# Attention values with V's features stationary and the softmax division once per batch, in a four-layer kernel on one Trainium2 core

## The chip, the cores and the metric

The kernel runs on one core of one Trainium2 chip. The metric is the device time of one execution in microseconds; the kernel before took 3045.8 us in the median of 3 runs.

## The reference

32 sequences of 256 tokens with 128 features, in float32, pass through four residual layers: an attention with 16 heads of 64, an attention with 4 heads followed by a mixture of 8 experts with 2 chosen and one shared, a one-head attention with a composite score, and a second mixture of 8 experts. The change touches the first layer alone:

```python
x = _rmsnorm(tokens, norm_w)
q = x @ Wq
k, v = jnp.split(x @ Wkv, 2, axis=-1)
q, k, v = (split(q), split(k), split(v))              # [b, 16, 256, 64]
q, k = _head_rmsnorm(q, q_gamma), _head_rmsnorm(k, k_gamma)
sim = jnp.einsum('bhid,bhjd->bhij', q, k)
sim = jnp.tanh(sim / 50.0) * 50.0 * 64 ** (-0.5)
attn = jax.nn.softmax(sim, axis=-1)
out = jnp.einsum('bhij,bhjd->bhid', attn, v)
return out.transpose(0, 2, 1, 3).reshape(b, n, 1024) @ Wo
```

The logits are bounded by the clamp, so the kernel takes exp without a maximum and divides by the sum of the exponentials at the end.

## The kernel before, in words

The 8192 tokens are cut into 16 units of 512 tokens, two sequences ("batches") each. Two streams of work are woven into each other on every engine. Steps that begin with `a_` are the first attention, of the unit that is one ahead (two with a `+`); the steps `f_`, `m_:0`, `l_` and `m_:1` are the second attention, the first mixture (9 experts with the shared one), the third attention and the second mixture (8 experts of two halves, 16 `m_up` steps) of the present unit. So one pass through the loop holds both batches of the first attention of unit i+1 and the other three layers of unit i: batch 0 beside `f_` and mixture 0, batch 1 beside `l_` and mixture 1.

The order of the work is written out by hand in `PE_ORDER`, `ACT_ORDER` and `DVE_ORDER` (lines 92 to 136); GpSimd (POOL) walks through `DVE_ORDER` too and does only the steps that it has. `passes` (line 422) runs a first pass with the `a_` steps alone, then the steady passes, and a last one without `a_` steps. Each engine works its list strictly in order, and semaphores (`Signal`) join the engines. `warm` (line 758) is two matmuls of 512 columns whose result nobody reads; 22 such steps stand in each steady pass. SP loads a batch of tokens when `a_out` has added the previous ones (line 445) and stores a unit after its last expert.

One batch of the first attention: `a_norm`, `a_centre`, `a_turn` (line 511) normalise and transpose; `a_qk` (524) and `a_v` (535) project; `a_scale` and `a_pairs` (543) normalise q and k per head and transpose them, so that `qT` and `kT` hold two heads of 64 features per 128 partitions. Then for each of 8 pairs of heads g: `a_scores` (563) makes 4 matmuls, keys on the PSUM partitions and the 256 queries along the free axis, ScalarE takes tanh (821) and exp (813) into one of three buffers `pT`, and `a_values` (578) makes 8 matmuls with 128x128 of `pT` stationary and 128 columns of V moving: V carries a column of ones after each head's 64 features, so that each result holds the queries on partitions, 64 features and the softmax sum. All 8 write the one bank `A_OUT`. VectorE takes the reciprocal of the 4 sums and multiplies into `ao` (985, 986). After 8 pairs `a_turn_out` (593) transposes `ao` in two steps of 8 transposes per batch, ScalarE and VectorE copy one half each into `aoT` (832, 993), and `a_out` (603) multiplies by Wo in 16 matmuls.

A mixture: `m_turn_x` (622) transposes the normalised tokens, `m_router` scores the experts, and each `m_up` (735) makes a gate and a value product of three matmuls each (`split_mm`, 502: high and low parts), ScalarE takes tanh of the gate (911), VectorE makes the gated product and the hidden values (1184, 1190), `m_down` (744) multiplies back and VectorE adds the result to `xr` (1205). The next `m_up` waits until the gate bank has been read.

Of the kernel before, what the change touches and what calls it, by code (L numbers as in the profile page):

```python
# [71 lines left out]
def pieces(a, b, vector, count):  # L72
# [20 lines left out]
    a_qk:0,0,0 a_qk:0,0,1 f_turn_x a_qk:0,1,0 f_project a_qk:0,1,1 f_scores:0 f_scores:1 warm:0,0 warm:0,3 a_v:0  # L93
    warm:0,1 f_turn:0 f_turn:1 a_v:1 f_scores:2 warm:0,4 f_scores:3 f_values:0 a_pairs:0,0,0 f_turn:2 f_turn:3
    a_pairs:0,0,1 f_values:1 a_pairs:0,1,0 warm:3,0 warm:3,2 f_out a_pairs:0,1,1 warm:3,3 warm:3,4 warm:3,1
    a_scores:0 a_scores:1 a_scores:2 m_turn_x:0 warm:3,6 a_values:0 m_router:0 a_scores:3 m_up:0,0 a_values:1
    a_scores:4 a_values:2 m_up:0,1 a_scores:5 m_down:0,0 m_up:0,2 a_values:3 a_scores:6 m_down:0,1 m_up:0,3
# [5 lines left out]
    a_scores:8 a_scores:9 warm:2,0 a_scores:10 m_turn_x:1 a_values:8 a_scores:11 m_router:1 a_values:9 m_up:1,0
    a_scores:12 m_up:1,1 a_values:10 m_up:1,2 m_down:1,0 m_up:1,3 a_scores:13 m_up:1,4 a_values:11 m_up:1,5
    m_down:1,1 m_up:1,6 a_scores:14 a_values:12 m_up:1,7 m_down:1,2 m_up:1,8 a_scores:15 a_values:13 m_up:1,9
    m_down:1,3 m_up:1,10 a_values:14 m_up:1,11 m_down:1,4 m_up:1,12 m_down:1,5 m_up:1,13 a_values:15 m_up:1,14
# [6 lines left out]
    m_top_a:0 m_up:0,0 a_scores:3 m_top_b:0 m_up:0,1 a_scores:4 a_scores:5 m_up:0,2 a_scores:6 m_up:0,3 m_up:0,4
    a_scores:7 a_values:6 m_up:0,5 m_up:0,6 m_up:0,7 m_up:0,8 a_turn_out:0 a_turn_out:1 a_qk:1,0,0 a_qk:1,0,1
    a_qk:1,1,0 l_project a_qk:1,1,1 l_scores:0 a_v:2 l_scores:1 a_v:3 l_exp:0 a_pairs:1,0,0 l_exp:1
    a_pairs:1,0,1 l_values:0 l_turn:1 l_values:1 a_scores:8 a_scores:9 a_scores:10 m_up:1,0 a_scores:11 m_up:1,1
    m_top_b:1 m_up:1,2 m_up:1,3 a_scores:12 m_up:1,4 m_up:1,5 a_scores:13 m_up:1,6 m_up:1,7 a_scores:14 m_up:1,8
# [5 lines left out]
    f_turn_x a_qk:0,0,0 a_qk:0,0,1 f_project a_qk:0,1,0 f_scores:0 f_scores:1 a_scale:0,0,0 a_qk:0,1,1 f_turn:0  # L123
    a_scale:0,0,1 f_turn:1 a_scale:0,1,0 f_scores:2 f_scores:3 f_values:0 f_turn:2 f_turn:3 a_scale:0,1,1
    f_values:1 a_pairs:0,1,0 f_out a_pairs:0,1,1 f_norm f_centre a_norm:1 m_turn_x:0 a_values:0 m_router:0
    m_top_a:0 m_top_b:0 m_up:0,0 a_values:1 a_values:2 m_top_c:0 m_up:0,1 m_down:0,0 m_up:0,2 m_down:0,1
    a_values:3 m_up:0,3 m_down:0,2 m_up:0,4 a_values:4 a_centre:1 m_down:0,3 m_up:0,5 a_values:5 m_down:0,4
    m_up:0,6 m_down:0,5 m_up:0,7 a_values:6 m_down:0,6 m_up:0,8 a_values:7 m_down:0,7 a_turn:1 a_turn_out:0
    a_turn_out:1 m_down:0,8 l_norm l_centre a_out:0 l_turn_x a_qk:1,0,0 a_qk:1,0,1 a_qk:1,1,0 l_project
    a_scale:1,0,0 a_scale:1,0,1 a_qk:1,1,1 l_theta:0 l_theta:1 a_scale:1,1,0 l_turn:0 a_scale:1,1,1  # L130
    a_pairs:1,1,0 l_values:1 l_out a_pairs:1,1,1 l_norm2 l_centre2 m_turn_x:1 a_values:8 m_router:1 m_top_a:1
    m_up:1,0 a_values:9 m_top_b:1 m_up:1,1 m_top_c:1 a_values:10 m_up:1,2 m_down:1,0 m_up:1,3 m_up:1,4 m_up:1,5
# [1167 lines left out]
```

## Time and profile before

| what | us |
|---|---|
| median of 3 runs (lowest, highest) | 3045.8 (3045.78, 3048.3) |
| the profiled execution, its device time | 3043.77 |
| its span in the trace | 3042.0 |
| PE busy | 2919.0 (96%) |
| DVE busy | 2172.6 (71%) |
| ACT busy | 1449.9 (48%) |
| POOL busy | 487.1 (16%) |

PE is TensorE, DVE VectorE, ACT ScalarE, POOL GpSimd. A float32 matmul appears as two records of 128x128 or 256 columns; records overlap in the pipeline, so what a step costs on PE is read from its start to the start of the next step, and not from the duration that the row states. In a timeline each row gives start, duration, engine, line, operation, tiles, shapes and count. In the windows each row gives the stretch, its length and, for PE, PEld (weight loads), DVE, ACT and POOL, the busy us and the instructions, then TensorE's granted clock as a share of full speed, the DMA share and GB/s.

### The profile page before, as it was taken

The numbers are of one execution on the slowest core, as the hardware profiler recorded it, in microseconds if no ns is written. First come the engines' busy times: TensorE is split into PE (matmuls) and PEld (weight loads), VectorE is DVE, ScalarE is ACT, GpSimd is POOL, SyncE is SP. The second block draws the span as 40 slices with busy tenths as digits, with TensorE's granted clock in tenths as the row PEclk, the third lists the DMA queues.
The fourth block names the chain that finished last, engine by engine and source line by source line (L and its number), as shares of the span: only waits on it lengthen the run. The fifth ranks groups of instructions, "written<-read, shape, count | busy, mean of one in ns | idle before, by whom it ended". The sixth has DMA issues, their size and how long they took to land.

```text
span 3042.0 us, 50846 instructions
## 1 busy us (share of the span) xinstructions
PE 2919.0 (96%) x20128; PEld 2436.2 (80%) x20128; DVE 2172.6 (71%) x5559; ACT 1449.9 (48%) x2369; POOL 487.1 (16%) x246
## 2 busy tenths in 40 slices
PE   5899999999999999999999999999999999999977
PEld 4688888887888888888887888888888887888855
DVE  5477777767777677777767777677777767777665
ACT  3455554445445355454445545355454445545322
POOL 1212111101111012111111111012111111111000
PEclk9999999999999999999999999999999999999979
DMA  2000000000000000000000000000000000000000
GB/s 104 4 1 3 6 3 6 3 1 6 3 6 3 6 1 3 6 3 6 3 1 6 3 6 3 6 1 3 6 3 6 3 1 6 3 6 1 5 1 4
DMA packets 19404, 19.28 MB, mean 6 GB/s; under 512 B 1120, under 2 KB 17888, under 8 KB 19040
## 3 DMA queue, kind: packets, MB, share of 16 engines
q1 hardware_dynamic: 19168, 16.03, 1.6%
q8 instruction: 160, 2.62, 0.4%
q14 instruction: 76, 0.62, 0.1%
HBM read 11.84 MB, written 4.19 MB: 5 GB/s over the span
## 4 chain that ended last, share of the span: by engine, by line
PE 73%; DVE 16%; POOL 5%; ACT 3%; issue 3%; DMA 0%; SPq 0%; POOLq 0%; DVEq 0%; ACTq 0%
PE PS L508 24%; PE PS L589 16%; PE PS L754 11%; PE PS L574 8%; POOL rn L480 3%; PE PS L609 2%; PE PS L673 2%; PE PS L651 2%; PE PS L560 2%; ACT arena L844 2%; PE PS L660 2%; POOL prs L485 1%; PE PS L627 1%; DVE arena L977 1%; DVE ss L964 1%
## 5 line engine op out<-in xcount | busy, mean ns | idle before, releaser
L911 ACT ACTIVATE arena<-PS 128x512 f32<-128x512 f32 x400 | 238.7, 597 | 773.7 <-PE PS L508 773.7
L589 PEld LDWEIGHTS PS<-vx,pT 128*128 128x128 f32 x4096 | 488.1, 192 | 39.6 <-issue 20.9
L589 PE MATMUL PS<-vx,pT 128*128 128x128 f32 x4096 | 505.9, 276 | 5.7 <-DVE arena L986 3.3
L1184 DVE SCALAR_TENSOR_TENSOR arena<-arena,PS 128x512 f32<-128x512 f32 x400 | 274.0, 685 | 271.3 <-ACT arena L911 269.5
L754 PEld LDWEIGHTS PS<-WF,arena 128*128 128x128 f32 x3200 | 385.4, 192 | 42.8 <-issue 33.7
L754 PE MATMUL PS<-WF,arena 128*128 128x128 f32 x3200 | 410.6, 278 | 3.3 <-DVE xr L1205 1.7
L480 POOL TENSOR_TENSOR rn<-ss,half_neg 128x16 f32<-128x16 f32 x128 | 372.0, 2932 | 167.3 <-DVE ss L965 167.3
L508 PE MATMUL PS<-xTh,WH 128*128 128x512 f32 x864 | 379.5, 439 | 7.5 <-DVE arena L1184 6.7
L485 POOL TENSOR_TENSOR prs<-parg,half_neg 128x8 f32<-128x8 f32 (+1 forms) x64 | 74.5, 1164 | 1855.7 <-DVE parg L1070 961.6
L821 ACT ACTIVATE pT<-PS 128x1024 f32<-128x1024 f32 x256 | 258.4, 1022 | 189.4 <-PE PS L574 189.4
L508 PE MATMUL PS<-xTl,WH 128*128 128x512 f32 x864 | 344.5, 399 | 0.0
L1205 DVE SCALAR_TENSOR_TENSOR xr<-PS,comb,xr 128x128 f32<-128x128 f32 x1024 | 287.2, 343 | 78.3 <-PE PS L754 78.3
L508 PE MATMUL PS<-xTh,WL 128*128 128x512 f32 x864 | 342.8, 397 | 0.0
L574 PE MATMUL PS<-arena 64*128 64x256 f32 x2048 | 284.1, 402 | 14.6 <-DVE arena L977 10.8
L1190 DVE TENSOR_TENSOR arena<-arena,PS 128x512 f32<-128x512 f32 x400 | 274.7, 687 | 13.8
L813 ACT ACTIVATE pT<-pT 128x1024 f32<-128x1024 f32 x256 | 268.9, 1057 | 0.0
L574 PEld LDWEIGHTS PS<-arena 64*128 64x128 f32 x2048 | 186.4, 188 | 88.7 <-issue 56.2
L791 ACT ACTIVATE arena<-PS 128x512 f32<-128x512 f32 x256 | 146.1, 593 | 173.9 <-PE PS L508 167.3
L761 PE MATMUL PS<-WH 128*128 128x512 f32 x704 | 216.8, 420 | 0.0
L508 PEld LDWEIGHTS PS<-xTh,WH 128*128 128x128 f32 x864 | 165.2, 191 | 50.4 <-DVE arena L1184 21.1
L508 PEld LDWEIGHTS PS<-xTl,WH 128*128 128x128 f32 x864 | 163.7, 189 | 42.9 <-DVE xTl L1012 4.1
L508 PEld LDWEIGHTS PS<-xTh,WL 128*128 128x128 f32 x864 | 165.4, 191 | 19.9
(149 smaller groups left out, 4537.9 us busy)
## 6 DMA issues: line engine op xcount, KB each, us to landing
xin<-in_x SPq DMA_DIRECT2D x32, 128.0 KB, 2.1
out_x<-xr SPq DMA_DIRECT2D x16, 256.0 KB, 2.3
arena<-in_wr SPq DMA_DIRECT2D x7, 512.0 KB, 6.0
WF<-in_wf SPq DMA_DIRECT2D x1, 2240.0 KB, 14.3
arena<-in_wr SPq DMA_DIRECT2D x2, 578.0 KB, 7.0
arena<-in_wr SPq DMA_DIRECT2D x1, 196.0 KB, 7.4
arena<-in_wr SPq DMA_DIRECT2D x1, 144.0 KB, 5.8
VEC<-in_vec SPq DMA_DIRECT2D x1, 128.0 KB, 3.4
```

What stands on the lines that cost most here:

```text
L480: pool.tensor_tensor(rn[:, t, heads], ss[:, t, heads], half_neg[:, 0:H], ALU.pow).then_inc(rn_ready.sem, 1)
L508: last = pe.matmul(dst, stationary, moving, start=w_part is wh and x_part is xh, stop=x_part is xl)
L574: last = pe.matmul(bank(2 * s + e)[:, kc * SEQ:kc * SEQ + SEQ], kT[rows, j, kc * P:kc * P + P], qT[rows, j, :], start=True, stop=True)
L589: last = pe.matmul(bank(A_OUT)[:, c0:c0 + P], pT[:, g % 3, e, kc, qc * P:qc * P + P], vx_flat[:, v0:v0 + P], start=(kc == 0), stop=(kc == 1))
L754: last = pe.matmul(bank(B_ONE)[:, t * P:t * P + P], hid[:, s % 4, t * P:t * P + P], WF[:, m.down_col(s):m.down_col(s) + D], start=(j == 0) ...
L761: pe.matmul(bank((A_OUT, SHARED, B_TWO, B_TWO)[where]), WH[:, 0:P], WH[:, 0:512], start=True, stop=True)
L813: act.activation(v, v, ACT.Exp, scale=CLAMP * DH ** -0.5).then_inc(p_ready.sem, 1)
L821: act.activation(pT[:, g % 3].rearrange("p a b c -> p (a b c)"), banks(2 * (g % 2), 2), ACT.Tanh, scale=DH / CLAMP).then_inc(tanh_done.sem, 1)
L911: act.activation(th[:, s % 2, :], bank(B_TWO), ACT.Tanh, scale=0.5).then_inc(m.th_ready.sem, 1)
L1184: dve.scalar_tensor_tensor(gated[:, s % 2, :], th[:, s % 2, :], 1.0, bank(B_TWO), ALU.add, ALU.mult)\
L1190: dve.tensor_tensor(hid[:, s % 4, :], gated[:, s % 2, :], bank(B_TWO + 1), ALU.mult)\
L1205: last = dve.scalar_tensor_tensor(xr[:, t, :], y[:, t * P:t * P + P], comb[:, t, c:c + 1], xr[:, t, :], ALU.mult, ALU.add)
```

## The change

`a_values` now keeps V stationary, 128 keys by 64 features, and moves the 256 queries of `pT`. The two heads of a pair write partitions 0 to 63 and 64 to 127 of the same PSUM columns; it is 4 matmuls in place of 8, and the result has the features on partitions, as `a_out` needs it. The ones column, `ao`, `a_turn_out` and the per-pair reciprocal and product go. In their place:

- `a_keep` on ScalarE copies each pair's raw result (128x256) from PSUM into `aoT`; the next `a_values` and `a_turn` wait for it.
- `a_add` on POOL adds the two key halves of `pT` for each pair (128x512) into `key_sums`; the tanh that reuses that `pT` buffer waits for it.
- `a_sums` on PE, once per batch: 16 matmuls against a 0/1 matrix `pick` (128x32 stationary, 256 columns moving), on four strips of 32 output columns, sum over the keys. VectorE takes one reciprocal of 128x256.
- `a_share` on PE, once per batch: 8 matmuls on strips of 32 rows spread the reciprocals to the 64 features of each head, into four banks. VectorE multiplies `aoT` by them in place, four products of 128x512; `a_out` takes its matmuls in the order of these strips and waits strip by strip.

All three orders are rewritten. `warm` steps per steady pass go from 22 to 16: the 9 beside `f_` become 7, one in mixture 0 goes, and the 12 beside `l_` become 9. Setup writes `pick` and `spread` on VectorE. The start of the weights' preparation on VectorE is tied to the `a_values` places in `DVE_ORDER` of the first pass, which stand earlier now.

```diff
 PE_ORDER = """
...
-    m_down:0,5 m_up:0,7 m_down:0,6 m_up:0,8 a_values:7 m_down:0,7 a_turn:1 a_turn_out:0 a_turn_out:1 m_down:0,8
-    a_out:0 a_qk:1,0,0 l_turn_x a_qk:1,0,1 warm:1,1 a_qk:1,1,0 l_project a_qk:1,1,1 l_scores:0 l_scores:1
...
-    a_turn:0+ a_turn_out:2 a_turn_out:3 m_down:1,6 m_up:1,15 a_out:1 m_down:1,7
...
+    warm:3,0 warm:3,3 a_scores:2 m_turn_x:0 a_values:0 m_router:0 m_up:0,0 a_scores:3 a_values:1 a_scores:4
...
+    m_up:0,7 a_values:7 m_down:0,6 a_turn:1 a_sums:0 m_up:0,8 m_down:0,7 a_share:0 m_down:0,8 a_out:0 a_qk:1,0,0
+    a_qk:1,0,1 l_turn_x warm:1,1 a_qk:1,1,0 l_project a_qk:1,1,1 a_v:2 l_scores:0 warm:1,3 a_v:3 l_scores:1
...
+    m_up:1,12 m_down:1,5 m_up:1,13 a_values:15 m_up:1,14 a_turn:0+ a_sums:1 m_down:1,6 a_share:1 m_up:1,15
+    a_out:1 m_down:1,7
 DVE_ORDER = """
...
+    m_down:0,6 a_turn:1 a_sums:0 m_up:0,8 a_add:7 m_down:0,7 a_share:0 m_down:0,8 l_norm l_centre a_out:0
...
+    l_norm2 a_norm:0+ l_centre2 a_add:8 m_turn_x:1 m_router:1 m_top_a:1 m_top_b:1 m_up:1,0 m_up:1,1 m_top_c:1
...
+    m_down:1,5 m_up:1,13 m_up:1,14 a_turn:0+ a_sums:1 a_share:1 a_add:15 m_down:1,6 m_up:1,15 a_out:1 b_norm+
+    m_down:1,7 b_centre+
...
+            def a_add(i, g):
+                pool.wait_ge(p_ready.sem, p_ready.at(i, g + 1))
+                pool.tensor_tensor(key_sums[g % HP].rearrange("p (e q) -> p e q", e=2), pT[:, g % 3, :, 0, :],
+                                   pT[:, g % 3, :, 1, :], ALU.add).then_inc(keys_added.sem, 1)
...
             def a_values(i, g):
                 pe.wait_ge(p_ready.sem, p_ready.at(i, g + 1))
                 if j:
-                    pe.wait_ge(o_normed.sem, o_normed.at(i, g))
-                for qc in range(2):
+                    pe.wait_ge(o_kept.sem, o_kept.at(i, g))
+                for kc in range(2):
                     for e in range(2):
-                        c0 = (qc * 2 + e) * P
-                        for kc in range(2):
-                            v0 = (kc * H + 2 * j + e) * (DH + 1)
-                            last = pe.matmul(bank(A_OUT)[:, c0:c0 + P], pT[:, g % 3, e, kc, qc * P:qc * P + P],
-                                             vx_flat[:, v0:v0 + P], start=(kc == 0), stop=(kc == 1))
+                        last = pe.matmul(bank(A_OUT)[e * DH:e * DH + DH, 0:SEQ], vx[:, kc, 2 * j + e, :],
+                                         pT[:, g % 3, e, kc, :], start=(kc == 0), stop=(kc == 1))
...
+            def a_sums(i, b):
+                pe.wait_ge(keys_added.sem, keys_added.at(i, HP * (b + 1)))
+                pe.wait_ge(tanh_done.sem, tanh_done.at(i, HP * (b + 1)))
+                for n in range(4):
+                    for strip in range(HALF):
+                        e = n % 2
+                        last = pe.matmul(bank(0)[32 * strip:32 * strip + 32, 0:SEQ], pick[:, n, :],
+                                         key_sums[HALF * (n // 2) + strip][:, e * SEQ:e * SEQ + SEQ],
+                                         start=(n == 0), stop=(n == 3))
+                last.then_inc(sums_psum.sem, 1)
+            def a_share(i, b):
+                pe.wait_ge(share_ready.sem, share_ready.at(i, b + 1))
+                for n in range(2):
+                    for strip in range(HALF):
+                        rows = slice(32 * strip, 32 * strip + 32)
+                        last = pe.matmul(bank(strip)[:, n * SEQ:n * SEQ + SEQ], spread[rows, n, :], share[rows, :],
+                                         start=True, stop=True)
...
              def a_scores(i, g):
                 if g % HP >= 3:
                     act.wait_ge(o_psum.sem, o_psum.at(i, g - 2))
+                    act.wait_ge(keys_added.sem, keys_added.at(i, g - 2))
...
+            def a_keep(i, g):
+                j = g % HP
+                act.wait_ge(o_psum.sem, o_psum.at(i, g + 1))
+                act.activation(aoT[:, :, j * P:j * P + P], bank(A_OUT, SEQ).rearrange("p (t q) -> p t q", t=2), ACT.Copy).then_inc(o_kept.sem, 1)
...
 +            def a_sums(i, b):
+                dve.wait_ge(sums_psum.sem, sums_psum.at(i, b + 1))
+                dve.reciprocal(share, bank(0, SEQ)).then_inc(share_ready.sem, 1)
+            def a_share(i, b):
+                dve.wait_ge(o_kept.sem, o_kept.at(i, HP * (b + 1)))
+                for strip in range(HALF):
+                    v = aoT.rearrange("p t (n s q) -> p n s t q", n=2, s=HALF)[:, :, strip]
+                    dve.wait_ge(share_psum.sem, share_psum.at(i, HALF * b + strip + 1))
+                    dve.tensor_tensor(v, v, bank(strip).rearrange("p (n t q) -> p n t q", n=2, t=2), ALU.mult)\
+                       .then_inc(o_scaled.sem, 1)
```

## Rows read from the trace of the kernel before

**Rows 1.** Page: busy us, share of span and instructions of each engine.
```profile
PE 2919.0 (96%) x20128; PEld 2436.2 (80%) x20128; DVE 2172.6 (71%) x5559; ACT 1449.9 (48%) x2369; POOL 487.1 (16%) x246
```

**Rows 2.** Windows of one steady pass, cut at its four token transposes.
```profile
513.61:547.57 33.96, 32.69 (x256) 24.50 (x256) 29.83 (x47) 22.55 (x47) 12.56 (x6) 1.00 0.01 1
547.57:598.66 51.09, 50.96 (x370) 44.51 (x368) 35.95 (x119) 20.31 (x29) 1.64 (x2) 1.00 0.00 1
598.66:628.08 29.42, 28.49 (x165) 23.08 (x165) 23.22 (x46) 21.92 (x39) 13.84 (x6) 1.00 0.02 5
628.08:696.28 68.20, 68.01 (x473) 59.05 (x471) 45.21 (x135) 25.63 (x37) 2.33 (x2) 1.00 0.02 7
sum 182.67, PE 180.16 PEld 151.14 DVE 134.21 ACT 90.41 POOL 30.38; mean PE 45.04 PEld 37.79 DVE 33.55 ACT 22.60 POOL 7.59
```

**Rows 3.** Windows of the last unit, no first attention beside it.
```profile
2888.79:2922.19 33.40, 26.18 (x176) 18.45 (x176) 17.50 (x27) 10.42 (x29) 1.01 (x1) 0.81 0.00 1
sum 153.21, PE 118.18 PEld 90.48 DVE 92.52 ACT 33.86 POOL 4.12; mean PE 29.55 PEld 22.62 DVE 23.13 ACT 8.47 POOL 1.03
```

**Rows 4.** Timeline of PE in that steady pass.
```profile
520.90 1.18 PE L761 MATMUL PS<-WH 128*128 128x512 f32 x4
521.92 0.40 PE L508 MATMUL PS<-WH,xTh_a 128*128 128x512 f32 x1
...
530.53 1.07 PE L673 MATMUL PS<-arena,fv 128*32 128x256 f32 x16
531.41 1.05 PE L673 MATMUL PS<-arena,ones 128*32 128x256 f32 x16
532.39 1.09 PE L560 MATMUL PS<-ident,arena 128*128 128x128 f32 x8
...
557.27 2.02 PE L589 MATMUL PS<-vx,pT 128*128 128x128 f32 x16
559.05 0.48 PE L508 MATMUL PS<-xTh,WH 128*128 128x512 f32 x1
...
560.62 1.13 PE L574 MATMUL PS<-arena 64*128 64x256 f32 x8
561.68 1.16 PE L754 MATMUL PS<-WF,arena 128*128 128x128 f32 x8
...
590.78 1.91 PE L599 MATMUL PS<-ident,arena 128*128 128x128 f32 x16
592.53 1.06 PE L754 MATMUL PS<-WF,arena 128*128 128x128 f32 x8
593.42 3.74 PE L609 MATMUL PS<-WF,arena 128*128 128x128 f32 x32
```

**Rows 5.** Groups by form: busy, mean ns, idle before.
```profile
L1190 DVE TENSOR_TENSOR arena<-arena,PS 128x512 f32<-128x512 f32 x400 | 274.7, 687 | 13.8
...
L986 DVE TENSOR_TENSOR arena<-PS,rd_a 128x256 f32<-128x256 f32 x256 | 108.6, 424 | 8.8
...
L1048 DVE RECIPROCAL arena<-PS 128x256 f32<-128x256 f32 x32 | 56.2, 1757 | 27.8 <-PE PS L673 27.8
...
L985 DVE RECIPROCAL rd_a<-PS 128x4 f32<-128x4 f32 x256 | 45.5, 178 | 92.9 <-PE PS L589 92.4
...
L993 DVE COPY arena<-PS 128x512 f32<-128x512 f32 x64 | 42.5, 684 | 2.0 <-PE PS L599 2.0
...
L832 ACT ACTIVATE arena<-PS 128x512 f32<-128x512 f32 x64 | 38.2, 597 | 145.6 <-PE PS L599 145.6
...
L493 POOL TENSOR_TENSOR xl<-xr,VEC 128x512 f32<-128x512 f32 x16 | 17.6, 1100 | 19.7 <-DVE xn L1004 19.7
...
L892 ACT ACTIVATE arena<-PS 128x256 f32<-128x256 f32 x32 | 12.3, 383 | 24.5 <-PE PS L717 24.5
```

**Rows 6.** Timeline of DVE at the end of mixture 0.
```profile
593.67 1.12 DVE L1205 SCALAR_TENSOR_TENSOR xr<-PS,comb,xr 128x128 f32<-128x128 f32 x4
```

**Rows 7.** Timeline of POOL in the same pass, its powers for the heads.
```profile
517.32 11.49 POOL L480 TENSOR_TENSOR rn<-ss,half_neg 128x16 f32<-128x16 f32 x4 [4.92 <-DVE ss L965]
```

**Rows 8.** Line 970 on DVE: duration minimum, median, maximum (ns), first and last start.
```profile
L970 DVE TENSOR_TENSOR arena<-arena,rn x128: 1211/1215/1232, 32.1 to 2809.4; 128x1024 f32<-128x1024 f32 x128
```

More of the change, by code:

```diff
@@ L92 @@
 PE_ORDER = """
[L93 to L97, printed above, removed]
@@ L103 @@
[L103 to L106, printed above, removed]
-    a_turn:0+ a_turn_out:2 a_turn_out:3 m_down:1,6 m_up:1,15 a_out:1 m_down:1,7
+    a_qk:0,0,0 a_qk:0,0,1 f_turn_x a_qk:0,1,0 f_project f_scores:0 f_scores:1 warm:0,0 warm:0,2 warm:0,1
@@ new lines @@
+    warm:0,3 a_qk:0,1,1 f_turn:0 f_turn:1 a_v:0 f_scores:2 a_v:1 f_scores:3 a_pairs:0,0,0 f_values:0
+    a_pairs:0,0,1 f_turn:2 f_turn:3 a_pairs:0,1,0 f_values:1 a_pairs:0,1,1 f_out warm:3,1 a_scores:0 a_scores:1
+    warm:3,0 warm:3,3 a_scores:2 m_turn_x:0 a_values:0 m_router:0 m_up:0,0 a_scores:3 a_values:1 a_scores:4
+    m_up:0,1 m_down:0,0 m_up:0,2 a_values:2 a_scores:5 a_values:3 a_scores:6 m_down:0,1 m_up:0,3 m_down:0,2
+    m_up:0,4 a_values:4 a_scores:7 a_values:5 m_down:0,3 m_up:0,5 a_values:6 m_down:0,4 m_up:0,6 m_down:0,5
@@ L113 @@
[L113 to L117, printed above, removed]
@@ L120 @@
+    m_up:1,14 m_up:1,15
 """
 DVE_ORDER = """
[L123 to L132, printed above, removed]
@@ L133 @@
-    a_values:11 a_norm:0+ m_down:1,1 m_up:1,6 m_up:1,7 a_values:12 a_centre:0+ m_down:1,2 m_up:1,8 m_up:1,9
-    a_values:13 m_down:1,3 m_up:1,10 m_up:1,11 m_down:1,4 a_values:14 m_up:1,12 m_down:1,5 m_up:1,13 a_values:15
-    a_turn:0+ a_turn_out:2 m_up:1,14 a_turn_out:3 m_down:1,6 m_up:1,15 a_out:1 b_norm+ m_down:1,7 b_centre+
+    f_turn_x a_qk:0,0,0 f_project a_qk:0,0,1 f_scores:0 f_scores:1 a_qk:0,1,0 f_turn:0 a_scale:0,0,0
+    a_scale:0,0,1 f_turn:1 a_qk:0,1,1 a_scale:0,1,0 f_scores:2 f_scores:3 a_scale:0,1,1 f_values:0 f_turn:2
@@ L136 @@
+    a_add:12 m_down:1,3 m_up:1,10 m_down:1,4 a_values:14 a_values:15 m_up:1,11 m_up:1,12 a_add:13 a_add:14
+    m_down:1,5 m_up:1,13 m_up:1,14 a_turn:0+ a_sums:1 a_share:1 a_add:15 m_down:1,6 m_up:1,15 a_out:1 b_norm+
+    m_down:1,7 b_centre+
 """
@@ L219, in program @@
         raw = arena[:, 0:4096].rearrange("p (t n) -> p t n", t=2)
-        ao = raw[:, :, 0:INNER]
+        key_sums = [None] * HP
+        halves = sb("key_sums", [P, HALF, 2 * SEQ])
+        for g in range(HP):
+            key_sums[g] = halves[:, g, :] if g < HALF else raw[:, g % HALF // 2, g % 2 * 512:g % 2 * 512 + 512]
+        pick = sb("pick", [P, 4, 32])
+        spread = sb("spread", [P, 2, P])
+        quarter = sb("quarter", [P, 4])
         aoT = raw[:, :, INNER:2 * INNER]
@@ new lines, in a_out @@
+            def a_out(i, b):
+                for t in range(2):
+                    for n in range(HP):
+                        strip, j = n // 2, n // 2 + HALF * (n % 2)
+                        if t == 0 and n % 2 == 0:
+                            pe.wait_ge(o_scaled.sem, o_scaled.at(i, HALF * b + strip + 1))
+                        last = pe.matmul(bank(A_OUT)[:, t * D:t * D + D], aoT[:, t, j * P:j * P + P],
+                                         WF[:, C_WO + j * D:C_WO + j * D + D], start=(n == 0), stop=(n == HP - 1))
@@ L774, in _ @@
                 "a_turn": a_turn, "a_qk": a_qk, "a_v": a_v, "a_pairs": a_pairs, "a_scores": a_scores,
-                "a_values": a_values, "a_turn_out": a_turn_out, "a_out": a_out,
+                "a_values": a_values, "a_sums": a_sums, "a_share": a_share, "a_out": a_out,
                 "f_turn_x": lambda i: turn_x(i, 0), "f_project": f_project, "f_scores": f_scores, "f_turn": f_turn,
```

105 lines of the change are left out of this document (53 added, 52 removed).

## The prediction

> **What bounds the kernel now.** I read the engines' totals first: PE is busy for 2919.0 of 3042.0 us, no other engine above 71% [rows 1]. Then the windows of one steady pass, cut where each layer of the second stream transposes its tokens [rows 2]. PE is full in the two mixture stretches (50.96 of 51.09 us, 68.01 of 68.20) and has only about one us free in each of the two attention stretches, where part of its work is the `warm` filler. DVE has 134.21 busy of 182.67 us, ACT 90.41, POOL 30.38. So in the mixtures, where all the `a_values` stand, a microsecond of PE work is a microsecond of time, as long as nothing else moves up to take its place. The windows of the last unit [rows 3] show what the second stream needs when nothing runs beside it: 153.21 us, and 33.40 for its first stretch, at 0.81 of the clock. Beside the first attention that stretch takes 33.96. It is near its own chain of dependences already; the whole pass is not (182.67 against 153.21).
>
> The 15 passes of 182.67 us make 2740 of the span; the other 302 us (first attention alone, last unit alone) I leave unchanged, within 5 us.
>
> **The change, part by part,** per pass of two batches.
>
> *Values.* 8 matmuls of 128 columns cost 1.78 us from their start to the next step's (557.27 to 559.05) [rows 4]. Now there are 4 of 256 columns, in pairs on two column halves. Two neighbours: the second attention's values have 32-column stationaries on four strips, and 8 matmuls of 256 columns take 0.88 us (530.53 to 531.41), with the change to another kind of step 0.98 (531.41 to 532.39); `a_scores` has the same shape as the new step, two pairs of 256 columns, but on row halves: 1.06 (560.62 to 561.68) [rows 4]. A 256-column matmul alone would be 2 x 1.78/8 = 0.445 us, so both neighbours run side by side. I take 1.00, between the two that include the change of step, and keep 0.88 and 1.06 as ends. 16 x 0.78 = 12.5 us less (11.5 to 14.4).
>
> The Trainium skill ("TensorEngine Tiling (Array Packing)", Tiling Modes) says that changing the tiling mode drains the array. By that rule alone every new values step, which stands between steps of other modes, would cost like the `a_scores` row, and the saving would be its lower end, 11.5 us; the 0.88 and 0.98 above agree in direction.
>
> *Transposes out.* Two steps of 8 take 1.75 us per batch (590.78 to 592.53) [rows 4]: 3.5 less.
>
> *Sums and spreading.* `a_sums` is 16 matmuls of 256 columns on four strips, just what the two halves of the second attention's values are: 1.86 us (530.53 to 532.39), 3.7 more per pass. `a_share` is 8 matmuls of 256 columns on four row strips; if four run at once it is two rounds, like `a_scores`, 1.06, if two, twice that: 2.1 more (to 4.2); I take 2.1, since four strips ran at once above.
>
> Needed work on PE: -12.5 - 3.5 + 3.7 + 2.1 = -10.2 us.
>
> *Warm.* 6 steps fewer at 0.51 (two in 1.02, 520.90 to 521.92) [rows 4] is 3.1, but a filler stands where PE would wait. I count half, -1.5 (0 to -3.1).
>
> *VectorE* loses 16 x (0.178 + 0.424) = 9.6 and 4 x 0.684 = 2.7, gains 2 x 1.757 for reciprocals of the same 128x256 and 8 x 0.69 for products: 3.3 less in all [rows 5]. *ScalarE* gets 16 copies of 128x256 at 0.383 and loses 4 x 0.597: 3.7 more on 90 [rows 5]. *POOL* gets 16 additions at 1.10, the one row of that shape [rows 5]: 17.6 on 30 of about 173. All three are covered by PE as long as their steps come in time; uncovered, a late addition would hold the tanh behind it on ScalarE, and behind that the mixture's tanh, and so VectorE and the next `m_up`.
>
> *New waits.* (a) At the start of mixture 0 the router waits for two conversions on VectorE, about 1.4 us at 0.69 for 128x512 [rows 5]; a warm step and 1.78 of values covered it, now 1.00 does: +0.5. (b) End of batch 0: after `a_sums` the reciprocal (1.76) is covered by `m_up:0,8` (1.57, 559.05 to 560.62 [rows 4]) and `m_down:0,7` (0.89, 592.53 to 593.42 [rows 4]). But VectorE then has the two products of `m_up:0,8` (1.4), the addition of `m_down:0,7` (1.12 [rows 6]) and four scalings (2.75) in a row; `m_down:0,8` on PE waits for that addition, about 0.95 us, and `a_out` for the fourth scaling, 0.4. The last mixture addition and the next layer norm now stand behind the scalings. From that addition's start to the next transpose were 5.0 us (593.67 [rows 6] to 598.66 [rows 2]), and `a_out` with now two `a_qk` steps covers them. (c) End of batch 1: only `m_down:1,6` (about 1.8) covers the reciprocal, and the scalings stand ahead of `m_up:1,15`'s products: +0.6. Together +2.5 (0 to 11: both batches' reciprocal, share and scalings, 5.6 each, bare).
>
> Moved at no cost: `a_norm:0+` goes to the wait of `l_norm2` for POOL, ahead of the first addition in POOL's queue; the tokens that it reads were loaded a stretch earlier. SP's queue keeps its order.
>
> **The sum.** -10.2 - 1.5 + 2.5 = -9.2 us per pass, 173.5 in place of 182.67; 15 x 9.2 = 138. From the profiled execution, 3043.8, that is 2905.8; the median of the runs stands 2.0 above it, so 2908. By the tiling rule alone it would be 2923.
>
> **Rivals.**
>
> *Most of it is absorbed.* The attention stretches do not shrink (33.96 against 33.40 says so for the first), so the warm steps give nothing, and one batch's chain of reciprocal, share and scalings lies bare: -10.2 + 5.6 = -4.6, 69 us, 2977. For it: VectorE is at 29.83 of 33.96 in the first attention stretch [rows 2]. Against: the mixtures, where the saving lies, are full of PE alone.
>
> *Everything is gained.* No new wait, all warm steps counted: -13.3, 200 us, 2846.
>
> *POOL's additions hold VectorE up.* This ends slower. If every addition of 1.10 us stopped VectorE on the path, 16 x 1.10 = 17.6, against 9.2 gained: +8.4 a pass, +126, 3172; from 9 such additions in 16 on it is slower than before. Against: while POOL computes powers from 517.32 to 528.81 [rows 7], VectorE works through products at line 970, which never take more than 1.232 us with a median of 1.215 [rows 8]. The Trainium skill ("SBUF — State Buffer", SBUF: two separate sides) has such a rule: GpSimd and VectorE share a pair of ports, and a GpSimd instruction and a VectorE instruction with two SBUF inputs or in a two-port mode exclude each other for a whole instruction. The trace of line 970 does not show it; by the same rule the mixture's VectorE instructions, which read one operand from PSUM, would not collide.
>
> *The halves do not run side by side.* Then the change does not do what it says: values keep 4 x 0.445 = 1.78, and -3.5 + 5.8 - 1.5 + 2.5 = +3.3 a pass, +50, 3095. The strips of the second attention's values speak against it.
>
> **How the numbers follow.** Forecast 0.56 (its own range 2860 to 2955: values 0.88 to 1.06, new waits 0 to 5), absorbed 0.22, everything 0.12, POOL 0.05, halves 0.02, no change 0.02, some other new wait that ends slower 0.01. About 0.2%, 6 us, can be told from no change here. Faster 0.90, same 0.02, slower 0.08. The range 2840 to 2985 takes in the forecast, "everything" and "absorbed" and leaves out the slower ones and the tails.
>
> **What would show it.** Right: values steps at 0.9 to 1.1 us from start to start; a steady pass near 173.5, with the two mixture stretches near 49 and 65 and the attention stretches near 33 and 28; PE still over 95% busy in the mixtures; the granted clock still 1.00 there, with fewer warm steps; additions at 1.10 and VectorE's rows unchanged beside them. Wrong: values at 1.4 or more; line 1190 longer than 0.69; attention stretches as long as before or longer; PE idle behind `a_sums`, `a_share` or `a_out` for more than some 3 us a pass, or the chain of waits leading through VectorE and POOL in the mixtures.

## The result and the profile after

The changed kernel takes 2955.34 us in the median of 4 runs (2954.73 to 2956.53), against 3047.05 for the kernel before: a ratio of 0.97, with a 95% interval of 0.9687 to 0.9712. It is 92 us faster; 138 were forecast. The time lies in the range, at the upper end of the forecast's own (2860 to 2955): it is 47 us above the forecast of 2908 and 22 below the rival of the absorbed gain, 2977.

The engines' totals after: PE has lost 154 us of busy time, POOL has gained 345.

```profile
PE 2764.9 (94%) x18912; PEld 2053.2 (69%) x18912; DVE 2175.5 (74%) x5148; ACT 1483.2 (50%) x2561; POOL 831.8 (28%) x502
```

The windows of one steady pass, cut at the same four token transposes as [rows 2], with the same columns:

```profile
497.23:531.70 34.47, 32.10 (x252) 23.68 (x252) 30.04 (x47) 22.16 (x47) 14.23 (x6) 1.00 0.00 1
531.70:580.82 49.12, 47.90 (x340) 34.43 (x341) 34.88 (x106) 22.73 (x36) 11.70 (x10) 1.00 0.00 1
580.82:610.48 29.66, 27.14 (x161) 21.09 (x160) 24.86 (x51) 22.62 (x40) 15.18 (x8) 1.00 0.02 5
610.48:674.65 64.17, 63.81 (x430) 47.86 (x431) 44.50 (x116) 24.93 (x41) 10.64 (x8) 1.00 0.03 7
sum 177.42, PE 170.96 PEld 127.06 DVE 134.28 ACT 92.44 POOL 51.75; mean PE 42.74 PEld 31.76 DVE 33.57 ACT 23.11 POOL 12.94
```

Read it stretch by stretch against [rows 2]: the two mixture stretches fell by 1.97 and 4.03 us, the two attention stretches grew by 0.51 and 0.24. Together 5.25 us. This pass is the only one whose last stretch takes 64.17; in the others it takes 63.7 to 63.9, and a pass is 5.6 us shorter than before. The 15 passes together are 85.2 us shorter (2656.8 for 2742.0 us); outside them the start gains 3.8 us and the last unit loses 1.8. The clock column is 1.00 throughout.

The timeline of PE in that pass, for the steps of [rows 4]:

```profile
533.87 0.33 PE L525 MATMUL PS<-WH,xTh 128*128 128x128 f32 x1 [0.50 <-DVE xTl L1046]
...
537.86 1.08 PE L604 MATMUL PS<-pT,vx 128*64 128x256 f32 x8
538.87 1.13 PE L592 MATMUL PS<-arena 64*128 64x256 f32 x8
...
566.92 1.07 PE L616 MATMUL PS<-key_sums,pick 128*32 128x256 f32 x16
567.81 1.05 PE L616 MATMUL PS<-arena,pick 128*32 128x256 f32 x16
...
571.27 1.15 PE L627 MATMUL PS<-pT,spread 32*128 32x256 f32 x16
573.13 1.13 PE L784 MATMUL PS<-WF,arena 128*128 128x128 f32 x8 [0.72 <-DVE xr L1239]
574.10 3.83 PE L639 MATMUL PS<-WF,arena 128*128 128x128 f32 x32
```

The first row is the router of mixture 0, for which PE waits 0.50 us. A values step goes from 1.78 to 1.01 (537.86 to 538.87). The first half of the sums takes 0.89, as in the neighbour that it was priced by. Before `m_down:0,8` PE waits 0.72 us for VectorE's previous addition, the wait that the prediction put at 0.95; `a_out` follows without a gap in the row.

The groups by form, for the operations of [rows 5]:

```profile
L496 POOL TENSOR_TENSOR arena<-pT 128x512 f32<-128x512 f32 x128 | 165.2, 1295 | 507.4 <-ACT pT L845 507.4
...
L867 ACT ACTIVATE arena<-PS 128x256 f32<-128x256 f32 x256 | 97.7, 382 | 84.9 <-PE PS L604 84.9
...
L1026 DVE TENSOR_TENSOR arena<-arena,PS 128x512 f32<-128x512 f32 x128 | 79.2, 681 | 22.7 <-PE PS L627 22.7
...
L1018 DVE RECIPROCAL pT<-PS 128x256 f32<-128x256 f32 x32 | 56.3, 1758 | 5.5 <-PE PS L616 5.5
```

ScalarE's copies, VectorE's scalings and its reciprocals cost what was assumed. POOL's additions take 1.30 in the mean in place of 1.10.

One more place is new. At the end of the third attention's stretch VectorE centres the tokens ahead of mixture 1, four instructions of 0.34 us. The timeline of VectorE there, the four in one row:

```profile
608.35 2.08 DVE L1038 TENSOR_SCALAR xn<-xr,mv,prs 128x128 f32<-128x128 f32 x4 [0.19 <-POOL prs L502]
```

The same timeline, in a narrow window that holds only the last of the four:

```profile
609.12 1.30 DVE L1038 TENSOR_SCALAR xn<-xr,mv,prs 128x128 f32<-128x128 f32 x1
```

And the timeline of POOL there:

```profile
608.95 1.39 POOL L496 TENSOR_TENSOR key_sums<-pT 128x512 f32<-128x512 f32 x1
```

POOL's addition starts at 608.95 and ends at 610.34. The centring that starts beside it, at 609.12, ends at 610.42, and the transpose that opens mixture 1 follows at 610.48. An instruction of 0.34 us has taken 1.30 because it could not finish before POOL did. Before the change POOL had nothing to do there.

A second VectorE instruction is held in the same way, in mixture 1: one of two products of 128x32 whose operands both lie in SBUF. The timeline of VectorE there, in a window that holds only that one:

```profile
621.15 1.30 DVE L1211 TENSOR_TENSOR arena<-arena 128x32 f32<-128x32 f32 x1
```

And that of POOL:

```profile
621.11 1.29 POOL L496 TENSOR_TENSOR key_sums<-pT 128x512 f32<-128x512 f32 x1 [5.53 <-ACT pT L845]
```

Before the change such a product never took more than 0.20 us. Both holds come once in each of the 15 passes.

### The profile page after: what moved, and what is told of

The parts are those of the page before. It is cut to its first block, busy times and chain, and to the rows that moved or that the text cites. A ratio compares the mean times of both kernels' runs of the same rounds, so it can differ in the third digit from the quotient of the medians.

```text
span 2954.7 us, 48419 instructions
## 1 busy us (share of the span) xinstructions
PE 2764.9 (94%) x18912; PEld 2053.2 (69%) x18912; DVE 2175.5 (74%) x5148; ACT 1483.2 (50%) x2561; POOL 831.8 (28%) x502
## 4 chain that ended last, share of the span: by engine, by line
PE 73%; DVE 14%; ACT 7%; issue 4%; POOL 3%; DMA 0%; SPq 0%; POOLq 0%; DVEq 0%; ACTq 0%
PE PS L525 29%; PE PS L784 12%; PE PS L604 8%; PE PS L592 5%; PE PS L639 4%; PE PS L578 3%; ACT arena L879 3%; PE PS L616 2%; POOL prs L502 2%; DVE xn L1038 2%; PE PS L791 2%; PE PS L657 1%; PE PS L681 1%; PE PS L703 1%; DVE arena L1082 1%
## 5 line engine op out<-in xcount | busy, mean ns | idle before, releaser
L491 POOL TENSOR_TENSOR rn<-ss,half_neg 128x16 f32<-128x16 f32 x128 | 384.0, 3018 | 194.0 <-DVE ss L1000 194.0
L784 PE MATMUL PS<-WF,arena 128*128 128x128 f32 x3200 | 417.4, 280 | 14.2 <-DVE xr L1239 12.4
L496 POOL TENSOR_TENSOR arena<-pT 128x512 f32<-128x512 f32 x128 | 165.2, 1295 | 507.4 <-ACT pT L845 507.4
L604 PE MATMUL PS<-pT,vx 128*64 128x256 f32 x2048 | 277.5, 392 | 13.3 <-ACT pT L845 8.5
L496 POOL TENSOR_TENSOR key_sums<-pT 128x512 f32<-128x512 f32 x128 | 167.3, 1307 | 281.7 <-ACT pT L845 281.7
L604 PEld LDWEIGHTS PS<-pT,vx 128*64 128x64 f32 x2048 | 125.3, 136 | 138.6 <-issue 62.9
```

The costliest lines, as they stand in the source:

```text
L491: pool.tensor_tensor(rn[:, t, heads], ss[:, t, heads], half_neg[:, 0:H], ALU.pow).then_inc(rn_ready.sem, 1)
L496: pool.tensor_tensor(key_sums[g % HP].rearrange("p (e q) -> p e q", e=2), pT[:, g % 3, :, 0, :], pT[:, g % 3, :, 1, :], ALU.add).then_inc( ...
L604: last = pe.matmul(bank(A_OUT)[e * DH:e * DH + DH, 0:SEQ], vx[:, kc, 2 * j + e, :], pT[:, g % 3, e, kc, :], start=(kc == 0), stop=(kc == 1))
L784: last = pe.matmul(bank(B_ONE)[:, t * P:t * P + P], hid[:, s % 4, t * P:t * P + P], WF[:, m.down_col(s):m.down_col(s) + D], start=(j == 0) ...
```

## Experiments

All are edits of the changed kernel, except that `old_orders` takes the orders of the kernel before. Times stand beside 2955.3 for the changed kernel. The kernel before, measured beside each, took 3045.6 to 3047.1 us, so a difference of 1 or 2 us says nothing.

**Halves one behind the other.** Both heads go to the same column half, so the second head's features lie in other columns of the bank.

```diff
-                for kc in range(2):
-                    for e in range(2):
-                        last = pe.matmul(bank(A_OUT)[e * DH:e * DH + DH, 0:SEQ], vx[:, kc, 2 * j + e, :],
+                for e in range(2):
+                    for kc in range(2):
+                        last = pe.matmul(bank(A_OUT)[0:DH, e * SEQ:e * SEQ + SEQ], vx[:, kc, 2 * j + e, :],
```

> Both heads of a pair use the same column half, one behind the other, so the second head's features land in other PSUM columns and the output is not the attention's. If the halves run side by side in the change, a values step now goes from 1.01 to 1.75 to 1.9 us; where PE bounds the mixtures that is 16 x 0.75 to 0.9 = 12 to 14 us a pass, 180 to 215 in all, 3135 to 3170. If the halves never ran side by side, the step and the time stay as they are. If the mixtures are bound by other chains by now, the step lengthens and the time grows by clearly less, to 3000 to 3080.

Measured: 3152.4 us, ratio to the kernel before 1.0348 (1.0332 to 1.0364). A values step takes 1.87 from start to start, 0.86 more. The mixture stretches of this run:

```profile
568.20:623.61 55.41, 54.70 (x340) 38.64 (x341) 34.86 (x106) 22.96 (x36) 11.68 (x10) 1.00 0.00 1
653.50:723.53 70.03, 69.66 (x432) 51.60 (x431) 44.55 (x116) 24.91 (x40) 10.58 (x8) 1.00 0.02 7
```

They are 6.3 and 5.9 us longer, against 6.9 and 6.0 us of added PE work (8 and 7 steps stand in them). So the two column halves do run side by side in the change, and without that it would be slower than the kernel before. Upwards, PE work in the mixtures turns into time almost in full.

**Half of the values.** Downwards it is another matter.

```diff
-                for kc in range(2):
+                for kc in range(1):
...
-                                         pT[:, g % 3, e, kc, :], start=(kc == 0), stop=(kc == 1))
+                                         pT[:, g % 3, e, kc, :], start=True, stop=True)
```

> The values step leaves out the second half of the keys: two matmuls instead of four, so the output is not the attention's. If PE still bounds the mixture stretches, each step saves another 0.4 us, 6 to 7 us a pass, 2850 to 2865. If the mixtures have come down to other chains, they stay at 48 to 49 and 63 to 64, 2935 to 2955.

Measured: 2898.9 us. A step takes 0.58, 0.43 less. The windows:

```profile
530.79:577.26 46.47, 44.66 (x309) 32.04 (x309) 34.79 (x106) 22.66 (x36) 11.73 (x10) 1.00 0.00 1
606.88:669.66 62.78, 61.32 (x403) 45.47 (x403) 44.77 (x116) 24.91 (x41) 10.66 (x8) 1.00 0.03 8
```

The first mixture falls by 2.65 of 3.4 us removed, the second by 1.4 of 3.0. Neither theory holds: the time falls between the two forecasts, PE's idle time in these stretches grows from 1.22 to 1.81 and from 0.36 to 1.46 us, and a further microsecond of PE work removed there returns about 0.6.

**POOL waits for the centring.** POOL's order gets one more step, ahead of the first addition of batch 1:

```diff
+                "l_centre2": lambda i: pool.wait_ge(b_xn.sem, b_xn.at(i, 4))})
```

> POOL's first addition of batch 1 waits until the token centring ahead of mixture 1 is done. Theory (port shared by VectorE and POOL): the last of the four centring instructions no longer takes 1.30 us but 0.34, the transpose behind it comes 0.96 us earlier in each of 16 passes, and the time falls by up to 15 us from 2955.3, to 2940 to 2950. Rival (the third attention's stretch is bound by the first attention's own chain, and the long centring is hidden): the centring shortens, the time stays within 3 us of 2955.

Measured: 2947.8 us, 7.5 less. The group of the centring:

```profile
L1036 DVE TENSOR_SCALAR xn<-xr,mv,prs 128x128 f32<-128x128 f32 x128 | 35.7, 342 | 23.0 <-POOL prs L499 23.0
```

The window of the stretch:

```profile
583.63:612.67 29.04, 27.05 (x162) 21.08 (x160) 23.90 (x51) 22.03 (x40) 14.15 (x8) 1.00 0.02 5
```

The mean of the centring is 0.342 again (128 instructions, 35.7 us in all; 50.2 in the change), and the stretch falls from 29.66 to 29.04. POOL's addition did hold VectorE up; about two thirds of the 0.96 us lay on the path. The product in mixture 1 is still held, 1.28 to 1.30 us; no run freed it, so what it costs is not known.

**The old order beside the second attention.** From `f_turn_x` to `m_turn_x:0` all three engines get the order of before (PE's part shown).

```diff
-    f_turn_x a_qk:0,1,0 f_project f_scores:0 f_scores:1 warm:0,0 warm:0,2 warm:0,1 warm:0,3 a_qk:0,1,1 f_turn:0
+    f_turn_x a_qk:0,1,0 f_project a_qk:0,1,1 f_scores:0 f_scores:1 warm:0,0 warm:0,3 a_v:0 warm:0,1 f_turn:0
...
```

> The stretch beside the second attention gets its old order back on every engine, the rest stays new. Theory (the new order lengthens the attention stretches): the first stretch falls from 34.47 to 33.96 or less, the time by 8 us or more, to 2947 or below, though it has two warm steps more. Rival (the stretch is bound by chains whatever the order): the stretch stays at 34.0 to 34.6, the time within 6 us of 2955.

Measured: 2949.9 us, 5.5 less. The stretch is 33.96 us, as long as before to the hundredth:

```profile
496.58:530.54 33.96, 32.70 (x256) 24.50 (x256) 29.83 (x47) 22.64 (x47) 12.55 (x6) 1.00 0.00 1
```

The new order had lengthened it by 0.5 us, with two fillers fewer.

**The old order beside the third attention.**

```diff
-    a_out:0 a_qk:1,0,0 a_qk:1,0,1 l_turn_x warm:1,1 a_qk:1,1,0 l_project
+    a_out:0 a_qk:1,0,0 l_turn_x a_qk:1,0,1 warm:1,1 a_qk:1,1,0 l_project
...
```

> The stretch beside the third attention gets its old order back on every engine (one a_qk step and one values step change stretches with it), the rest stays new. Theory (new order): the sum of the third and fourth stretch falls below 93.8, the time falls by 5 us or more. Rival (chains): the sum stays at 93.5 to 94.5, or grows because three warm steps come back; the time is 2950 to 2975.

Measured: 2956.8 us (2953.4 to 2960.8), no change that can be told. The three last stretches are 48.60, 29.42 and 64.90, with the change 49.12, 29.66 and 64.17: the same sum (in the other passes, with 63.85 in the change, it is 0.3 longer).

**Shorter powers.** POOL's powers cover a quarter of the heads.

```diff
-                heads = slice(part * H, part * H + H)
-                pool.tensor_tensor(rn[:, t, heads], ss[:, t, heads], half_neg[:, 0:H], ALU.pow).then_inc(rn_ready.sem, 1)
+                heads = slice(part * H, part * H + 4)
+                pool.tensor_tensor(rn[:, t, heads], ss[:, t, heads], half_neg[:, 0:4], ALU.pow).then_inc(rn_ready.sem, 1)
```

> POOL's powers for the heads cover 4 of 16 heads; the other heads' queries and keys keep a constant factor, so the output is not the reference's. A power of 2.9 us should become about 1.0. Theory (the first attention's chain, which runs through four such powers, sets the length of both attention stretches): both stretches shorten, by 2 us or more together, 2925 or below. Rival (the second stream's own chain or VectorE's work sets them): the powers shorten and the stretches stay within 0.5 us, 2945 to 2957.

Measured: 2954.8 us. POOL's work falls from 14.23 to 6.69 us in the first stretch and from 15.18 to 9.49 in the third, which stay at 34.48 and 29.64. My theory that this chain sets them is wrong.

**Less norm work on VectorE.** Squares are summed, and heads scaled, for 4 heads in place of 16 (the other inverse norms are then those of 1).

```diff
+                sums = sums[:, 0:4]
-                link(chain_a, i, dve.tensor_reduce(sums, sq[:, t, :].rearrange("p (h d) -> p h d", d=DH), AX_X, ALU.add))
+                link(chain_a, i, dve.tensor_reduce(sums, sq[:, t, 0:4 * DH].rearrange("p (h d) -> p h d", d=DH), AX_X, ALU.add))
...
-                v = raw[:, t, part * INNER:part * INNER + INNER].rearrange("p (h d) -> p h d", d=DH)
+                v = raw[:, t, part * INNER:part * INNER + 4 * DH].rearrange("p (h d) -> p h d", d=DH)
-                dve.tensor_tensor(v, v, rn[:, t, part * H:part * H + H].unsqueeze(2).broadcast_to([P, H, DH]), ALU.mult)\
+                dve.tensor_tensor(v, v, rn[:, t, part * H:part * H + 4].unsqueeze(2).broadcast_to([P, 4, DH]), ALU.mult)\
...
```

> VectorE's sums of squares and head scalings cover 4 of 16 heads, so the other heads stay unnormalised and the output is not the reference's; about 7 us of VectorE's work leave each attention stretch. Theory (VectorE's queue sets the attention stretches): each shortens by 1.5 us or more, 2910 or below. Rival (the second stream's own chain through PE, ScalarE and VectorE sets them): each shortens by less than 1 us, 2930 to 2955.

Measured: 2947.5 us. The windows of the two attention stretches:

```profile
498.05:532.08 34.03, 31.98 (x253) 23.76 (x253) 24.03 (x47) 22.16 (x47) 13.42 (x6) 1.00 0.00 1
581.18:610.83 29.65, 27.13 (x162) 21.08 (x160) 18.71 (x51) 22.63 (x40) 15.21 (x8) 1.00 0.02 5
```

VectorE loses 6 us in each (30.04 to 24.03, 24.86 to 18.71), the stretches 0.44 and 0.01. The old order gives about as much as the 0.44; beyond it VectorE's amount of work does not set them either.

**No fillers.** All `warm` steps go from `PE_ORDER`.

```diff
-    warm:3,0 warm:3,3 a_scores:2 m_turn_x:0 a_values:0 m_router:0 m_up:0,0 a_scores:3 a_values:1 a_scores:4
+    a_scores:2 m_turn_x:0 a_values:0 m_router:0 m_up:0,0 a_scores:3 a_values:1 a_scores:4
...
```

> All 16 filler steps are gone from the change; nothing else. Theory (fillers stand only where PE would wait, and there is work enough to keep the clock): the granted clock stays 1.00 in the steady passes, the attention stretches shorten by 0 to 1 us each, 2930 to 2957. Rival (the fillers hold the clock): the granted clock falls below 0.95 in an attention stretch and the time rises, 2970 to 3100.

Measured: 2965.4 us, 10 more. Two stretches beside the second attention, then two beside the third:

```profile
498.60:533.11 34.51, 28.83 (x239) 21.46 (x239) 30.05 (x47) 22.19 (x47) 14.23 (x6) 1.00 0.00 1
1206.15:1242.13 35.98, 30.38 (x239) 22.78 (x239) 30.14 (x47) 22.42 (x47) 14.23 (x6) 0.95 0.00 1
582.25:611.54 29.29, 23.46 (x143) 17.97 (x141) 24.77 (x51) 22.52 (x40) 15.16 (x8) 1.00 0.02 6
1291.24:1322.67 31.43, 26.15 (x144) 20.35 (x142) 24.86 (x51) 22.41 (x40) 15.16 (x8) 0.89 0.02 5
```

In 25 of the 30 attention stretches the granted clock stays at 1.00, though PE is busy for only 28.83 of 34.51 us and 23.46 of 29.29; there the first stretch keeps its length and the third loses 0.37. So a filler taken away gives next to nothing, which the sum had counted at half its price. In the other five, one beside the second attention and four beside the third, the granted clock falls to 0.95 or 0.89 in the mean of the stretch, which takes 1.5 or 2.1 us longer than its like in the same run. With the fillers of the change the clock is 1.00 in all 30, and in every other run it falls in one attention stretch at most, the first. These five cost 10.0 us, and the last unit, where the clock is low in both runs, 2.4 (157.3 us from its first transpose to the end, 154.9 with the change); against that, the 0.37 in each of the 15 passes gives 5.5 back. Together that is 6.9 of the 7.5 us between the profiled executions, 2964.0 and 2956.5. Both theories hold in part: most stretches need no filler, and without fillers the clock does not always hold. Why it fell in these five is not shown.

**A short chain at the end of a batch.** The reciprocal covers 8 queries, the scalings 8 of each 128.

```diff
-                dve.reciprocal(share, bank(0, SEQ)).then_inc(share_ready.sem, 1)
+                dve.reciprocal(share[:, 0:8], bank(0, 8)).then_inc(share_ready.sem, 1)
...
-                    dve.tensor_tensor(v, v, bank(strip).rearrange("p (n t q) -> p n t q", n=2, t=2), ALU.mult)
+                    few = v[:, :, :, 0:8]
+                    dve.tensor_tensor(few, few, bank(strip).rearrange("p (n t q) -> p n t q", n=2, t=2)[:, :, :, 0:8], ALU.mult)
```

> The reciprocal covers 8 of 256 queries and the scalings 8 of each 128; the rest of the attention's output stays undivided, so the output is not the reference's. Their 1.76 and 4 x 0.69 us per batch become some 0.2 each. Theory (waits at the end of a batch, predicted at 2.0 us a pass): the mixture stretches shorten by 1.5 to 3 us a pass together, 2910 to 2935. Rival (the chain is covered by PE's other work): within 5 us of 2955.

Measured: 2944.5 us, 10.9 less. But the mixture stretches are 48.90 and 63.84, only 0.2 and 0 to 0.3 us shorter. By 490.39 us the run has reached the transpose that the change reaches at 497.23: some 6 of the 11 us come from the start, where no mixture stands beside the first attention and PE has nothing to do during the reciprocal. In the steady passes the reciprocal and the scalings are covered; the 0.72 us in front of `m_down:0,8` stay at 0.60 without them, so that wait belongs to the mixture's own products and addition.

**The new attention on the old orders.** `a_keep` and `a_add` stand where `a_values` stood, the sums and shares where the transposes stood. PE's end of batch 0:

```diff
-    m_down:0,5 m_up:0,7 m_down:0,6 m_up:0,8 a_values:7 m_down:0,7 a_turn:1 a_turn_out:0 a_turn_out:1 m_down:0,8
+    m_down:0,5 m_up:0,7 m_down:0,6 m_up:0,8 a_values:7 m_down:0,7 a_turn:1 a_sums:0 a_share:0 m_down:0,8
...
```

> The new attention on the old orders of all three engines: a_keep and a_add stand at the old places of a_values, a_sums and a_share at those of a_turn_out, 22 warm steps. Theory (the sums and shares need other work between them, which only the new orders give): PE waits for the reciprocal and the scalings bare, 5 to 7 us a pass against 10 us less work, 2970 to 3015. Rival (the new orders bring little): 2940 to 2960, as the change or better, because the first stretch keeps its old 33.96.

Measured: 3047.7 us (10 runs), ratio to the kernel before 1.0006 (0.9996 to 1.0016): no gain at all, and slower than either forecast. Its mixture windows:

```profile
560.61:612.85 52.24, 48.81 (x338) 34.74 (x337) 36.09 (x106) 22.22 (x35) 11.84 (x10) 0.97 0.00 1
642.26:710.16 67.90, 65.80 (x440) 49.85 (x438) 44.17 (x122) 27.43 (x43) 12.57 (x10) 0.97 0.02 7
```

PE's timeline at the end of batch 0:

```profile
599.98 1.07 PE L613 MATMUL PS<-key_sums,pick 128*32 128x256 f32 x16
600.87 1.05 PE L613 MATMUL PS<-arena,pick 128*32 128x256 f32 x16
603.79 1.57 PE L624 MATMUL PS<-pT,spread 32*128 32x256 f32 x16 [1.88 <-DVE pT L1015]
```

The attention stretches are those of before (33.98 and 29.41). In the mixtures most of the saved PE work has turned into waits: 1.88 us bare for the reciprocal in both batches, 1.28 for an exponential in the first mixture, and the clock is at 0.97 in both. Where exactly I put `a_keep` in ScalarE's order is one choice of several, so this bounds what a mere replacement gives in one such order, not in every one. The pass shown is one in which the clock falls in both mixtures: it falls in the first in 13 of the 15 passes and in the second in 6. Over the 15 passes the run gains 6.4 us, 0.4 a pass, and loses 12.8 at the start, where the first transpose of a steady pass comes at 159.62 us in place of 146.82; PE waits there nine times for an exponential, some 11 us, against twice before.

**Together.** First, the old order of the first stretch and POOL's wait.

> The old order of the stretch beside the second attention and POOL's wait for the centring, together. If the two are independent: 2955 - 5.5 - 7.5 = 2942, stretches 33.96 and 29.04. If one hides the other: 2947 to 2950.

Measured: 2940.4 us, stretches 33.97 and 29.06: the two gains add. Second, POOL's wait and two steps moved in the new order of the first stretch, on VectorE (the first pair of lines) and on ScalarE (the second):

```diff
-    a_qk:0,1,1 a_scale:0,1,0 f_scores:2 f_scores:3
+    a_qk:0,1,1 f_scores:2 a_scale:0,1,0 f_scores:3
...
-    a_pairs:0,0,0 f_scores:2 f_scores:3
+    f_scores:2 a_pairs:0,0,0 f_scores:3
```

> POOL's wait for the centring, and in the new order of the stretch beside the second attention the third maximum and its exponentials go ahead of a head scaling on VectorE and of a query copy on ScalarE. Theory (the second attention's own chain sets this stretch, and the first attention's steps stand in its way on VectorE and ScalarE): the stretch falls from 34.47 to 33.5 or less, the time to 2940 or less. Rival (VectorE's total work of 30 us sets it): the stretch stays at 34.0 to 34.6, 2944 to 2950.

Measured: 2938.6 us, ratio to the kernel before 0.9651 (0.9637 to 0.9664), the fastest of the runs that leave nothing out. The stretch is 33.98, in between the two forecasts, and not below the old order's; the time is the theory's.

## Why the prediction was right, and where it was not

*The work on PE* came out as priced. Values 1.01 for 1.00, sums and share as their neighbours, transposes gone: about 10 us a pass. That the halves run side by side is shown by `one_half`.

*The attention stretches* are the step that failed. The sum counted half of the removed fillers, 1.5 us, as time, and the last part put these stretches near 33 and 28. They came out at 34.47 and 29.66, longer than before, which the prediction itself had named as a sign of being wrong. From PE's work alone the first should have lost 1.0 us (two fillers) and the third about 1.9 (three fillers and an `a_qk` step out, a values step in); they grew by 0.51 and 0.24, so 2.9 us of work that left them bought nothing. `no_warm` shows the fillers there to be worth 0 and 0.37 us where the clock holds, and less than nothing where it falls. For the first stretch the runs name a floor: three runs with the old order, the rearranged new one, and the one with 6 us less on VectorE all end at 33.96 to 34.03, as the kernel before does. What owns the floor is open. The prediction read it as the second attention's own chain, from 33.40 us alone [rows 3]; but that was at a clock of 0.81, and in the last unit of `short_powers`, which leaves the second attention as it is, the same stretch took 30.48 at 0.89:

```profile
2801.59:2832.07 30.48, 22.04 (x173) 15.84 (x173) 17.32 (x27) 10.09 (x29) 1.01 (x1) 0.89 0.00 1
```

So that chain alone leaves 3.5 us free, and no run cut it. What holds the third at 29.0 stays open too: POOL's powers, VectorE's work and the order were ruled out one by one, and each alone.

*The rival of the absorbed gain* had its first half right, attention stretches that do not shrink, and its second half wrong: the batch's chain does not lie bare in the steady passes, `short_chain` moves them by 0.2 us. That the time came out nearer to this rival than to the forecast is in part luck: its 5.6 us were to come from a chain that costs almost nothing.

*POOL holding VectorE up* was given 0.05 as a rival in which every addition counts. Two of sixteen do in each pass, 0.96 and 1.11 us long; the removal of the first is worth 7.5 us in all, and the second was left in place. My argument from [rows 8] was too wide: it showed VectorE's products unhindered while a power was running, and I read it as a denial for all of POOL's instructions. The Trainium skill ("SBUF — State Buffer", SBUF: two separate sides) says that a GpSimd instruction and a VectorE instruction in a two-port mode exclude each other for the whole instruction; the centring at 1.30 in place of 0.34 us agrees, and so does the return to 0.342 in `wait_centre`. I checked the mixture's products with a PSUM operand against this rule, but neither its small products in SBUF nor the layer norm's instructions, and I called the move of `a_norm:0+` costless because of its data, without asking what `a_add:8` behind it would run beside. VectorE's busy time did not fall by the 3.3 us forecast either (134.21 and 134.28 in the windows); the two held instructions make up 2.1 of that, and the rest was not traced.

*The new waits* in the mixtures were put at 2.5 us a pass. By work alone (values, transposes, sums and shares, fillers, the `a_qk` step that enters) summed from start to start over the pass, the first mixture should have lost 3.9 and the second 5.8; they lost 1.97 and 4.03 (4.35 in the other passes), so about 3.4 us a pass went elsewhere. Some 1.3 of it is new idle time of PE, and most of that was foreseen: the router's, 0.5 forecast, 0.50 idle in the row; `m_down:0,8`'s, 0.95 forecast, 0.72 idle. The other 2.1 are steps that take longer while PE stays busy, above all `m_up` (1.51 in the mean before, 1.55 after) and `m_down` (0.90 and 0.86 in the two mixtures before, 0.93 and 0.89 after). The rows show where. Before, an `m_up`, the values step behind it, the `m_down` behind that and the next `m_up`:

```profile
575.71 0.48 PE L508 MATMUL PS<-xTh,WH 128*128 128x512 f32 x1
...
577.19 1.95 PE L589 MATMUL PS<-vx,pT 128*128 128x128 f32 x16
578.97 1.06 PE L754 MATMUL PS<-WF,arena 128*128 128x128 f32 x8
579.78 0.48 PE L508 MATMUL PS<-xTh,WH 128*128 128x512 f32 x1
```

After, an `m_up` with the values step behind it, and an `m_down` behind a values step with the next `m_up`:

```profile
542.38 0.51 PE L525 MATMUL PS<-xTh,WH 128*128 128x512 f32 x1
...
543.99 1.08 PE L604 MATMUL PS<-pT,vx 128*64 128x256 f32 x8
...
559.69 1.16 PE L784 MATMUL PS<-WF,arena 128*128 128x128 f32 x8
560.61 0.48 PE L525 MATMUL PS<-xTh,WH 128*128 128x512 f32 x1
```

From start to start the `m_up` goes from 1.48 to 1.61 and the `m_down` from 0.81 to 0.92. So the steps beside the new step, whose stationary is 128x64 among steps of 128x128, have become about 0.1 us longer. The prediction put that change of shape into the price of the step itself (1.00 for 0.88) and into nothing else. The mixture's own chain through ScalarE and VectorE is not the reason: in `one_half`, where it has more time, the mean `m_up` is as long, 1.55. That the shape is the reason is read from the rows; no run isolates it. `half_values` says what comes next: PE work that leaves these stretches from here on returns only in part.

*In sum*: forecast -10.2 - 1.5 + 2.5 = -9.2 a pass; measured -5.6. The work gave -9.6 and the one filler of mixture 0 -0.5; waits and longer steps in the mixtures took back 3.4, and the attention stretches 1.1, as they grew although an `a_qk` step gave way to a shorter values step.

*The orders* were treated as a carrier of the change. `old_orders` shows that they are more: with the old ones, and `a_keep` where I put it, the gain was nothing.

## What to carry to other kernels

When an engine that is nearly full gets less work, ask of each stretch what its second limit is, and cut the suspected one in a run: a stretch that runs alone in the same trace is a guide only at the same clock. Price the steps beside a new step, too. Fillers are no reserve: here they cost next to nothing where PE would wait anyway, and without them the clock fell in some passes. A reduction moved to the end of a batch is free only if other work is placed between its parts, so the change and its schedule have to be priced as one. Before giving GpSimd work, list what VectorE runs at that moment, the layer norms and the small products too.
